# Query bias folded into Wq of a linear-attention and mixture-of-experts layer

**Profile.** How to read it: one execution, slowest core, us unless ns; L and a number is a source line. 1 busy time by engine, 2 the same in 40 slices (tenths; PEclk the granted TensorE clock), 3 DMA queues, 4 the chain that set the end, 5 groups by cost and what they waited for, 6 DMA issues and landing times. The chain is left out here.

```text
span 1890.1 us, 26891 instructions
## 1 busy us (share of the span) xinstructions
PE 1765.7 (93%) x8625; PEld 1456.1 (77%) x8625; DVE 1296.0 (69%) x3320; ACT 717.6 (38%) x1232; POOL 712.6 (38%) x565
## 2 busy tenths in 40 slices
PE   7889999998989998999998989978989997999998
PEld 5678878877877877877886777767779996778886
DVE  5556666587578588668667669664157886587776
ACT  3334433233332333433333333332345554444443
POOL 1233220034215016214106116242367776665553
PEclk9989999999999999999999999988989998999999
DMA  5449984465556445564544557511189996443222
GB/s 188 144 157 342 336 324 160 161 232 189 190 204 227 150 144 199 205 225 164 199 161 168 200 218 237 190 35 46 42 282 326 322 316 239 134 127 95 86 74 91
DMA packets 139983, 355.78 MB, mean 188 GB/s; under 512 B 26582, under 2 KB 37718, under 8 KB 128344
## 3 DMA queue, kind: packets, MB, share of 16 engines
q1 hardware_dynamic: 101752, 309.33, 46.6%
q10 hardware_dynamic: 17632, 33.04, 5.0%
q0 software_dynamic: 20480, 11.94, 2.3%
HBM read 256.34 MB, written 153.09 MB: 217 GB/s over the span
## 5 line engine op out<-in xcount | busy, mean ns | idle before, releaser
L66 PE MATMUL a_q_ps<-a_wq,a_xq 128*128 128x512 f32 x512 | 203.2, 397 | 6.3 <-DMA a_wq<-wq_split 6.3
L67 PE MATMUL a_q_ps<-a_wq,a_xq 128*128 128x512 f32 x512 | 202.8, 396 | 0.0
L68 PE MATMUL a_q_ps<-a_wq,a_xq 128*128 128x512 f32 x512 | 202.4, 395 | 0.0
L909 DVE SCALAR_TENSOR_TENSOR a_sq<-a_q_exp,a_sq 128x512 f32<-128x512 f32 x128 | 95.0, 742 | 153.9 <-ACT a_sq L700 152.8
L698 ACT ACTIVATE a_q_exp<-a_q_ps 128x512 f32<-128x512 f32 x128 | 76.5, 598 | 320.3 <-PE a_q_ps L68 283.6
L540 POOL TENSOR_TENSOR shared_weights<-a_raw,shared_weights 128x512 fp32r<-128x512 f32 x64 | 83.2, 1300 | 276.4 <-ACT shared_weights L680 276.0
L919 DVE SCALAR_TENSOR_TENSOR a_q_exp<-a_sq,a_ksum 128x128 f32<-128x128 f32 x512 | 178.5, 402 | 0.0
L1845 POOL DMA_INDIRECT s_got<-expert_rows,slot_all x128 | 143.1, 1118 | 70.0 <-issue 34.4
L934 DVE TENSOR_TENSOR a_st<-a_tr_ps,a_st 128x512 fp32r<-128x512 f32 x128 | 88.0, 688 | 103.2 <-ACT a_st L705 103.0
L523 POOL TENSOR_TENSOR a_rstd<-a_mv,a_power 128x1 f32<-128x1 f32 x32 | 17.6, 551 | 344.6 <-DVE a_mv L852 341.6
L66 PE MATMUL a_out_ps<-a_mo_high,a_st 128*128 128x512 f32 x320 | 135.0, 422 | 5.9 <-DVE a_st L934 5.9
(11 more groups left out here) (309 smaller groups left out, 4968.5 us busy)
## 6 DMA issues: line engine op xcount, KB each, us to landing
a_wq<-wq_split SPq DMA_DIRECT2D x56, 1024.0 KB, 7.0
x_turned_split<-shared_weights SPq DMA_DIRECT2D x32, 512.0 KB, 2.6
a_xq<-x_turned_split SPq DMA_DIRECT2D x32, 512.0 KB, 5.3
slot_rows<-a_x_res SPq DMA_DIRECT2D x8, 2048.0 KB, 13.7
e_x_in<-slot_rows SPq DMA_DIRECT2D x32, 512.0 KB, 5.4
e_up<-in_up SPq DMA_DIRECT2D x32, 512.0 KB, 5.8
e_down<-in_down SPq DMA_DIRECT2D x32, 512.0 KB, 4.7
expert_rows<-e_y ACTq DMA_DIRECT2D x32, 512.0 KB, 6.1
```

The source lines that it names most:

```text
L66: pe.matmul(out, lhs[0], rhs[0], start=first, stop=False, skip_group_check=True)
L67: pe.matmul(out, lhs[0], rhs[1], start=False, stop=False, skip_group_check=True)
L68: return pe.matmul(out, lhs[1], rhs[0], start=False, stop=last, skip_group_check=True)
L909: dve.scalar_tensor_tensor(out=sq[:, s % 2, :], in0=q_exp[:, :], scalar=1.0, in1=sq[:, s % 2, :], op0=ALU.min, op1=ALU.add).then_inc(d_sq, 1)
```

**Old kernel.**

- time, median of 3: 1895.95 us (1895.68 to 1897.28)
- the profiled execution, its own time: 1891.85 us
- its span: 1890.1 us
- mean granted TensorE clock: 0.969
- TensorE busy: 1765.7 us (93%)
- VectorE busy: 1296.0 us (69%)
- ScalarE, GpSimd busy: 717.6 us, 712.6 us (38% each)

**Reference program.**

```python
x = x + layernorm(attention(layernorm(x)))     # x: (4, 1024, 512), float32
x = x + layernorm(ffn(layernorm(x)))           # 32 experts of 256 rows, and a shared expert

def attention(h):                              # 16 heads of 128
    q, k, v = h @ Wq.T + bq, h @ Wk.T + bk, h @ Wv.T + bv     # k, v: 4 heads
    sq, sk = elu(q) + 1, elu(k) + 1
    kv = einsum('bhsd,bhse->bhde', sk, v)      # k and v repeated to 16 heads
    norm = einsum('bhsd,bhd->bhs', sq, sk.sum(s))
    return (einsum('bhsd,bhde->bhse', sq, kv) / (norm + 1e-6)) @ Wo.T
```

**Patch.** 1 is added to each normalised feature when the turned tile is taken out of PSUM, in its high and its low part. On the chip, the sums of the columns of Wq are taken (three additions on GpSimd per group, then a product with a matrix of -1 on TensorE), the bias is added in the same PSUM bank, and 1/512 of the result is added to the group's four raw blocks on VectorE before they are split. The biases of keys and values, whose products stay, have the column sums of Wk and Wv subtracted once. The raw Wq is loaded by whole groups, into `acc` and `x_norm`. The bias product of the query step is gone. Set-up lines that only build constants are left out below.

```diff
@@ -313,13 +320,12 @@
-            def load_wq_raw(i):
-                if i < G * KC:
-                    g, b = i // KC, i % KC
-                    sp.wait_ge(p_wq, max(i - 1, 0))
-                    sp.dma_start(raw[:, 2 + i % 2, :].rearrange("p (j n) -> p j n", j=HPG),
+            def load_wq_raw(g):
+                sp.wait_ge(p_wq, KC * max(g - 1, 0))
+                for b in range(KC):
+                    sp.dma_start(wq_in[g % 2][:, b, :].rearrange("p (j n) -> p j n", j=HPG),
                                  d["wq"][g * HPG:(g + 1) * HPG, :, b * P:(b + 1) * P].rearrange("j p n -> p j n")
-                                 ).then_inc(in_wqraw[i % 2], 16)
+                                 ).then_inc(in_wqraw[g % 2], 16)
...
@@ -387,15 +393,16 @@
                 for row in range(2):
-                    at = 2 * (G + w) + row
+                    at = (2 * G, V_ROW)[w] + row
                     sp.dma_start(b_raw[at:at + 1, :], d[name]).then_inc(in_const, 16)
             sp.dma_start(wv_raw, d["wv"]).then_inc(in_wv, 16)
-            load_wq_raw(0)
-            load_wq_raw(1)
             for dst, name in ((before_me[:, :], "before_me"), (bias[:, :, :], "bias_corr"), 
             sp.dma_start(iota[:, :, :], d["iota"][:, 0:1, :]).then_inc(in_route, 16)
+            sp.wait_ge(d_set, WK_SPLIT)
+            sp.wait_ge(p_set, MEMSETS + 1)
+            load_wq_raw(0)
...
@@ -403,9 +410,14 @@
                     load_xq(0, m)
-                if m in (2, 3, 4, 5):
+                if m == 0:
+                    sp.wait_ge(d_set, WV_SPLIT)
+                    sp.wait_ge(p_set, MEMSETS + 3)
+                    load_wq_raw(1)
+                if 2 <= m < 2 + KC:
                     keep_wq(m - 2)
-                    load_wq_raw(m)
+                if m == 1 + KC:
+                    load_wq_raw(2)
                 if m == TPB - 1:
...
@@ -450,7 +462,8 @@
                         keep_wq(i)
-                        load_wq_raw(i + 2)
+                    if (n, t) == (0, 3):
+                        load_wq_raw(3)
                 if t == 3:
...
@@ -530,8 +548,17 @@
                 pool.wait_ge(a_wq, i + 1)
-                pool.tensor_tensor(wq[:, at, 1, :], raw[:, 2 + i % 2, :], wq[:, at, 0, :].bitcast(F32),
+                pool.tensor_tensor(wq[:, at, 1, :], wq_in[i // KC % 2][:, i % KC, :], wq[:, at, 0, :].bitcast(F32),
                                    ALU.subtract).then_inc(p_wq, 1)
+
+            def sum_wq(g):
+                w = wq_in[g % 2]
+                pool.wait_ge(in_wqraw[g % 2], 16 * KC * (g // 2 + 1))
+                pool.wait_ge(t_bq, SUMS + g)
+                pool.tensor_tensor(w_sum, w[:, 0, :], w[:, 1, :], ALU.add).then_inc(p_set, 1)
+                pool.tensor_tensor(w_sum2, w[:, 2, :], w[:, 3, :], ALU.add).then_inc(p_set, 1)
+                pool.wait_ge(p_set, MEMSETS + 3 + 3 * g + 2)
+                pool.tensor_tensor(w_sum, w_sum, w_sum2, ALU.add).then_inc(p_set, 1)
...
@@ -570,12 +597,22 @@
                     reciprocal_deviation(0)
+                    pool.wait_ge(in_wk, 16)
+                    pool.tensor_tensor(raw[:, 1, :], wk_raw[:, 2, :], wk_raw[:, 3, :], ALU.add).then_inc(p_set, 1)
+                    pool.wait_ge(in_wv, 16)
+                    pool.tensor_tensor(w_sum, wv_raw[:, 0, :], wv_raw[:, 1, :], ALU.add).then_inc(p_set, 1)
+                    pool.tensor_tensor(w_sum2, wv_raw[:, 2, :], wv_raw[:, 3, :], ALU.add).then_inc(p_set, 1)
                     reciprocal_deviation(1)
+                    sum_wq(0)
                 if m + 2 <= TPB:
                     wq_low(m - 1)
+                if m == 1:
+                    sum_wq(1)
+                if m == KC + 2:
+                    sum_wq(2)
                 if m == TPB - 1:
...
@@ -600,6 +637,8 @@
                         wq_low(i)
+                if (n, t) == (1, 0):
+                    sum_wq(3)
                 if t >= 1 and makes(n):
...
@@ -631,7 +670,9 @@
                 act.wait_ge(st_x, 16 * m)
-                act.activation(xt[:, 0, :, :], blocks(ka_ps), ACT.Copy).then_inc(a_xt, 1)
+                if m == 0:
+                    act.wait_ge(p_set, 5)
+                act.activation(xt[:, 0, :, :], blocks(ka_ps), ACT.Identity, bias=plus_one[:, :]).then_inc(a_xt, 1)
...
@@ -859,8 +906,34 @@
                 dve.wait_ge(a_xt, m + 1)
-                dve.tensor_tensor(xt[:, 1, :, :], blocks(ka_ps), xt[:, 0, :, :].bitcast(F32),
-                                  ALU.subtract).then_inc(d_xt, 1)
+                dve.scalar_tensor_tensor(out=xt[:, 1, :, :], in0=blocks(ka_ps), scalar=1.0,
+                                         in1=xt[:, 0, :, :].bitcast(F32), op0=ALU.add,
+                                         op1=ALU.subtract).then_inc(d_xt, 1)
+
+            def shift_wq(i):
+                g, b = i // KC, i % KC
+                w = wq_in[g % 2][:, b, :]
+                offset = wq_offset if g == G - 1 else out_ps[g][:, :]
+                if g == G - 1:
+                    dve.wait_ge(a_set, 4)
+                else:
+                    dve.wait_ge(t_bq, SUMS + g + 1)
+                dve.scalar_tensor_tensor(out=w, in0=offset, scalar=1.0 / C, in1=w, op0=ALU.mult,
+                                         op1=ALU.add).then_inc(d_wq, 1)
+
+            def bias_rows(part, first, rows):
+                at, whole = slice(first, first + rows), slice(first, first + P // 2)
+                done = (WK_SPLIT, WV_SPLIT)[part]
+                dve.wait_ge(t_bq, (3, SUMS)[part])
+                dve.tensor_tensor(b_raw[at, :], b_raw[at, :], kb_ps[at, :], ALU.add).then_inc(d_set, 1)
+                dve.wait_ge(d_set, done + 1)
+                dve.tensor_copy(b_high[whole, :], b_raw[whole, :]).then_inc(d_set, 1)
+                dve.wait_ge(d_set, done + 2)
+                dve.tensor_scalar(b_part[whole, :], b_high[whole, :].bitcast(F32), sign_row[whole, :], None,
+                                  ALU.mult).then_inc(d_set, 1)
+                dve.wait_ge(d_set, done + 3)
+                dve.scalar_tensor_tensor(out=brow[whole, :], in0=b_raw[whole, :], scalar=odd_row[whole, :],
+                                         in1=b_part[whole, :], op0=ALU.mult, op1=ALU.add).then_inc(d_set, 1)
...
@@ -940,50 +1013,53 @@
...
+                    dve.wait_ge(in_wk, 16)
+                    dve.tensor_tensor(raw[:, 0, :], wk_raw[:, 0, :], wk_raw[:, 1, :], ALU.add).then_inc(d_set, 1)
...
+                    bias_rows(0, 0, 2 * G + 2)
                     dve.wait_ge(a_set, 3)
                 keys(m)
+                if m == 0:
+                    bias_rows(1, V_ROW, 2)
                 if m + 1 < TPB:
                     scaled(m + 2)
+                if 1 <= m <= KC:
+                    shift_wq(m - 1)
+                if KC <= m < TPB:
+                    shift_wq(m)
                 values_low(m, tr_ps)
                     state(m)
+                    for b in range(KC):
+                        shift_wq(2 * KC + b)
...
@@ -1201,6 +1279,9 @@
                     turned_low(m)
+                if (n, t) == (2, 0):
+                    for b in range(KC):
+                        shift_wq(3 * KC + b)
                 if m is not None and t == 1 and m + 1 < NT:
...
@@ -1222,21 +1303,29 @@
+            def offset(g, ps):
+                pe.wait_ge(p_set, MEMSETS + 3 + 3 * g + 3)
+                pe.matmul(ps[:, :], pick[0:V_ROW, g, :], brow[0:V_ROW, :], start=True, stop=False,
+                          skip_group_check=True)
+                pe.matmul(ps[:, :], minus[:, :], w_sum, start=False, stop=True,
+                          skip_group_check=True).then_inc(t_bq, 1)
+
             def project(out, w_h, w_l, row, bias_due=0):
                 pe.wait_ge(d_set, bias_due)
-                return pe.matmul(out[:, :], pick[:, row, :], brow[:, :], start=False, stop=True,
+                half = slice(V_ROW, P) if row == G + 1 else slice(0, V_ROW)
+                return pe.matmul(out[:, :], pick[half, row, :], brow[half, :], start=False, stop=True,
                                  skip_group_check=True)
                 pe.wait_ge(a_k, 2 * m)
-                project(ps, wk_h, wk_l, G, 9).then_inc(t_k, 1)
+                project(ps, wk_h, wk_l, G, WK_SPLIT + 4).then_inc(t_k, 1)
             def values(m, ps):
-                project(ps, wv_h, wv_l, G + 1).then_inc(t_v, 1)
+                project(ps, wv_h, wv_l, G + 1, WV_SPLIT + 4).then_inc(t_v, 1)
...
@@ -1267,7 +1356,6 @@
                     pe.wait_ge(in_wqd[n % 2], 16 * ((n - G) // 2 + 1))
-                pe.matmul(q_ps[:, :], pick[:, g, :], brow[:, :], start=True, stop=False, skip_group_check=True)
                 order = (2, 3, 0, 1) if t == TPC - 1 else (0, 1, 2, 3)
...
@@ -1276,7 +1364,7 @@
                     last = three(pe, q_ps[:, :], (xq[:, t, 0, b, :], xq[:, t, 1, b, :]),
-                                 (wq[:, at, 0, :], wq[:, at, 1, :]), first=False, last=i == KC - 1)
```

(91 more changed lines are left out.)

**Estimate beforehand.** The prediction took TensorE to set the pace in the attention steps. From 1896 us it took 24 us for removed bias products and added 9 us for the additions: 1881 us, range 1870 to 1892.

**Outcome.** New time over old: 1.0189, so slower.

The changed kernel takes 1930.57 us (median of 4, 1923.76 to 1935.64) against 1895.82 us: a ratio of 1.0189, 95% interval 1.0163 to 1.0215. It is 35 us slower.

The account below looks back on a forecast made before the run.

Parts of the forecast that it names:

- TensorE sets the pace in the steps: Attention steps: TensorE is the busy engine; dropping 128 bias products at 0.23 us removes 29 us, of which 24 us count.
- The waits that were to take 5 us off: Query steps: where TensorE waits for the ScalarE and VectorE chain, the saving only lengthens a wait; 24 of 29 us counted.
- What is added costs 9 us on the path: Preparation: nine float32 products (about 13 us of TensorE), shifts, sums and the earlier Wq load, partly in idle time; 9 us.
- The strongest way to the other side: Preparation 16 us longer, steps giving only 10 us as VectorE's chain ends their waits: about 1902 us; slower had chance 0.08.

**Why the prediction was wrong.**

The forecast was 1881 us, 15 us faster; measured were 1930.57 us, 35 us slower. The gain was there: the removed bias products are worth 33 us. Two added costs took it back and as much again: the bias products of keys and values became 64 rows high instead of 128, which costs 30 us in the changed kernel (22 us by itself in the kernel before), and making the column sums of Wq on the chip costs 35 us, most of it in the preparation, where 9 us had been set down for all that was added.

- *TensorE sets the pace in the steps, and a removed product is worth 0.23 us, 29 us in all, of which 24 us count.* Right in mechanism and somewhat too low. With only the bias products left out of the kernel before it took 33 us less (25 to 42); steps without a product of keys or values became about 0.2 us shorter in the changed kernel too. The waits that were to take 5 us off didn't do so on balance: those for loads of the split Wq grew by 5 us, and others shrank by about as much.
- *What is added costs 9 us on the path.* This is the step that failed. The float32 products, sums and shifts were priced as busy time, part of it in idle time. The single operations were sized about right (a sum on GpSimd took 1.26 to 1.71 us, a shift on VectorE 0.68 us); what failed is where they stand. The engines run in order. TensorE's column-sum product of the second group stood 6.27 us before a sum that GpSimd had not made, with the product of values and all later key tiles behind it, and TensorE then ran near its lower clock level (0.52 granted from 50 to 60 us, 0.43 us a product). The third group's waited 3.7 us in the same way. The key sum, which ends the preparation, moved from 98.5 to 130.7 us. With all sums of Wq, their products and shifts left out, the changed kernel took 35 us less. Moving two products to places where their sums were ready took 11 us off, and brought the first query forward from 136.5 to 121.3 us.
- *Not in the sum at all: the height of the bias products of keys and values.* The diff splits `pick` and `brow` into two halves of 64 rows, and the prediction has no term for it. The weight load of such a product and the next weight load start only with their products, and not some 0.22 us ahead as in a full stream. From the product before it to the second one after it takes 1.08 us, where 0.70 us is usual, thus 0.38 us more, about as much as one and a half bias products. There are 64 of them. In the kernel before, this edit alone cost 22 us; with full height the changed kernel took 30 us less. The Trainium skill, page "TensorEngine Tiling (Array Packing)", section "Key Properties", states that a change of tiling mode drains TensorE. The trace fits that: the records give the form as 64*128 between products of 128*128, both weight loads start late, and the switch into 64 rows and back costs 0.38 us. That draining is what holds the loads back was not tested by itself.
- *The strongest way to the other side: the preparation 16 us longer, the steps giving only 10 us because VectorE ends their waits.* The direction of the first half was right, at half the size: the preparation became 32 us longer. The second half named the wrong mechanism: what the steps gave was taken back on TensorE itself, not by VectorE's chain.

The sum as the runs give it: -33 us for the products, +30 us for the height, +35 us for the sums of Wq, together +32 us; +35 us was measured. Each term is known to some 6 to 8 us, so the 3 us left for the group loads and the longer set-up can't be told from none. Without any sums the first query still came 4.7 us later than before (109.0 us against 104.3), but that kernel kept the 64-row products, which alone brought it to 105.8 us in the kernel before.

That the height is worth 30 us here and 22 us in the kernel before is in part luck. Of these 8 us, 5 us are two products that each waited 4.45 us in the changed kernel and 1.9 to 2.0 us with full height. In the changed kernel, and in the kernel before with products of either height, a small VectorE operation (128x4 elements, 0.17 us in the median) falls beside three GpSimd operations there, takes 4.4 us and ends with the last of them; what these products wait for stands behind it in VectorE's order. In the changed kernel with full height, and in the kernel before without the bias products of the query steps, it falls elsewhere and takes 0.17 us. The other 3 us are within the noise.

What stays open as well: of the 35 us of the sums, 27.5 us are there at the first query, and 11 us (2 to 20) were shown to be the place of two products. The rest, the sums' and shifts' own time, the first group's product and the lower clock among them, was not taken apart. In the changed kernel's profile TensorE also waits 15.3 us for loads of the split Wq, 6.3 us before. With the bias products alone left out it is 11.4 us, which fits shorter steps that meet these loads earlier; how much of the whole they cost was not measured by itself.

**What to carry to other kernels.**

Before a product is made smaller, look at the shapes in the stream around it: a product of 64 rows among products of 128 rows cost 0.38 us more than the same product filled up with zero rows to full height. Price set-up work by where it stands in each engine's order, not by its busy time: ask for each new product whether what it waits for is ready when the engine gets there, because all later work stands behind it. And measure the gross gain by leaving the removed work out of the kernel before; here that would have shown 33 us to earn, and so that the cost lay in what was added.

**What the runs showed of the hardware.**

A matmul with 64 rows of weights between matmuls with 128 rows cost 0.38 us more than a full one in its place, in the changed kernel and in the kernel before alike: neither its weight load nor the next one starts ahead, while the product before still runs. In the records the 64-row product itself is only a little longer (0.50 instead of 0.39 us); the loss is in the distances of the starts.

A VectorE operation on 128x4 elements that takes 0.17 us in the median took 4.40 to 4.43 us where it ran beside three GpSimd operations in a row, and ended within 0.1 us of the last of them. The kernel before, the changed kernel and three of the other kernels show it, twice each; why VectorE is held there no run tested.
